# Token energies on token rows, earlier key and value weights, and a reordered tail in a fused embedding, attention and feed-forward kernel

## What was changed

`hidden` now keeps the tokens on partitions: `xT` is the stationary operand and W1 the moving one. VectorE adds b1 (now a row spread over the partitions by a second matmul in `spread_bias`), ScalarE takes the tanh from SBUF, and VectorE multiplies by W2 and sums along the row, one instruction a tile. `energies` is gone from TensorE. The key and value weights are loaded first and the second transposed chunk before the first chunk of rows; the text ids come after the identity. The weights are centred before anything else on VectorE, and tile 0 uses centred weights like the others. `hidden(2)` comes after both transposes of the first chunk, and the ScalarE list still has its tanh ahead of the first evacuation. In the tail the text tile goes first through the copies, transposes and statistics, its columns share one product with those of tile 1, and `residual(0)` comes behind the first numerators.

```diff
...
-RAW_TILES = [0]
...
+Y_ORDER = [2, 0, 1]
+Y_OF = {t: i for i, t in enumerate(Y_ORDER)}
+
+TOK_COLS = [("W1", 256), ("b2", 1)]
+HID = P
...
-ROTATION = [("kv", 0), ("kv", 1), ("kv", 3), ("h", 2), ("h", 3), ("kv", 4), ("kv", 5), ("mean", 1), ("txt", 8),
+ROTATION = [("kv", 0), ("kv", 1), ("kv", 3), ("h", 3), ("kv", 4), ("kv", 5), ("mean", 1), ("txt", 8),
             ("q", 0), ("q", 1), ("kv", 6), ("kv", 7)]
...
-        IMG_COLS, TXT_COLS = slice(0, OWN_IMG), slice(OWN_IMG, N2)
-        p_txt, root_txt = ps[:, R_BANK[0], 0:OWN_TXT], ps[:, R_BANK[1], 0:OWN_TXT]
+        FIRST_COLS, LAST_COLS = slice(0, P), slice(P, N2)
+        p_first, p_last = ps[:, P_BANK, FIRST_COLS], ps[:, R_BANK[2], LAST_COLS]
+        root_first, root_last = ps[:, ROOT_BANK, FIRST_COLS], ps[:, R_BANK[0], LAST_COLS]
...
+            sp.dma_start(kvw[:], kv_w).then_inc(kv_in, 16)
             sp.dma_start(tokw[:], tok_w).then_inc(tok_in, 16)
             load_cols(0)
-            sp.dma_start(kvw[:], kv_w).then_inc(kv_in, 16)
+            load_cols(1)
             load_rows(0)
-            load_cols(1)
             load_rows(1)
...
-            act.dma_start(ids[:], ids_in_dram).then_inc(ids_in, 16)
             act.wait_ge(row_cleared, 1)
             act.dma_start(brow[0:1, :], kv_b).then_inc(row_in, 16)
             act.dma_start(idn[:], ident).then_inc(idn_in, 16)
+            act.dma_start(ids[:], ids_in_dram).then_inc(ids_in, 16)
...
             def spread_bias():
                 act.wait_ge(bias_done, 1)
                 nc.scalar.activation(bkv[:], ps[:, BIAS_BANK, 0:2 * D], ACT.Copy).then_inc(bias_ready, 1)
+                act.wait_ge(bias_done, 2)
+                nc.scalar.activation(btok[:], ps[:, TOK_BANK, 0:2 * HID].rearrange("p (s h) -> p s h", s=2), ACT.Copy).then_inc(bias_ready, 1)
 
             def hidden(c):
-                act.wait_ge(tok_done, c + 1)
-                nc.scalar.activation(hT[:, img_cols(c)], ps[:, hidden_bank(c), 0:CHUNK], ACT.Tanh, bias=b1c).then_inc(tanh_done, 1)
+                act.wait_ge(summed, c + 1)
+                nc.scalar.activation(hid[:, chunk_cols(c), :], hsum[:, chunk_cols(c), :], ACT.Tanh).then_inc(tanh_done, 1)
...
+            copy_y(2)
             copy_y(0)
             copy_y(1)
-            copy_y(2)
+            place_y(2)
             place_y(0)
             place_y(1)
-            place_y(2)
-            copy_p(IMG_COLS, ps[:, P_BANK, IMG_COLS], 1)
-            copy_p(TXT_COLS, p_txt, 2)
+            copy_p(FIRST_COLS, p_first, 1)
+            copy_p(LAST_COLS, p_last, 2)
...
+            def text_ids():
...
+            def add_b1(c):
+
+                cols, tiles = chunk_cols(c), len(CHUNK_TILES[c])
+                dve.wait_ge(bias_ready, 2)
+                dve.wait_ge(tok_done, c + 1)
+                b1 = btok[:, 0:1, :].to_broadcast([P, tiles, HID])
+                nc.vector.tensor_tensor(hsum[:, cols, :], halves(ps[:, hidden_bank(c), 0:CHUNK], tiles), b1, ALU.add).then_inc(summed, 1)
+
             def logits(c):
 
                 cols = chunk_cols(c)
-                dve.wait_ge(energy_done, c + 1)
+                dve.wait_ge(tanh_done, c + 1)
                 dve.wait_ge(tok_in, 16)
-                then(nc.vector.tensor_scalar(lg[:, 0, cols], energy_at(c), b2c, None, ALU.add))
+                for g in CHUNK_TILES[c]:
+                    ins = nc.vector.scalar_tensor_tensor(out=weighted[:], in0=hid[:, g, :], scalar=1.0, in1=btok[:, 1, :],
+                                                         op0=ALU.mult, op1=ALU.mult, accum_out=lg[:, 4, g:g + 1])
+                    then(ins)
+                then(nc.vector.tensor_scalar(lg[:, 0, cols], lg[:, 4, cols], b2c, None, ALU.add))
                 one = lg[:, 0, cols].rearrange("p (t o) -> p t o", o=1)
                 then(nc.vector.tensor_reduce(lg[:, 1, cols], one, AX.X, ALU.max))
                 nc.vector.tensor_tensor(lg[:, 2, cols], lg[:, 0, cols], lg[:, 1, cols], ALU.subtract).then_inc(logit_ready, 1)
...
-            def mean_rows():
-
-                cols = chunk_cols(0)
-                dve.wait_ge(bias_ready, 1)
-                dve.wait_ge(mean_done, 1)
-                then(nc.vector.scalar_tensor_tensor(out=mean_part[:], in0=mv[:, cols, 0], scalar=-float(D), in1=sc[:, cols], op0=ALU.mult, op1=ALU.mult))
-                for g in RAW_TILES:
-                    ins = nc.vector.scalar_tensor_tensor(out=mean_row[:], in0=ps[:, MEAN_BANK, 0:2 * D], scalar=mean_part[:, g:g + 1], in1=bkv[:],
-                                                         op0=ALU.mult, op1=ALU.add)
-                then(ins)
-
             def project(e):
                 kind, g = e
                 dve.wait_ge(proj_done, READY_OF[e])
                 bank = rotation_bank(e)
                 if kind == "kv":
-                    ins = nc.vector.scalar_tensor_tensor(out=kvt[:, g, :], in0=ps[:, bank, 0:2 * D], scalar=sc[:, g:g + 1],
-                                                         in1=mean_row[:] if g in RAW_TILES else bkv[:], op0=ALU.mult, op1=ALU.add)
+                    if g == 0:
+                        dve.wait_ge(bias_ready, 1)
+                    ins = nc.vector.scalar_tensor_tensor(out=kvt[:, g, :], in0=ps[:, bank, 0:2 * D], scalar=sc[:, g:g + 1], in1=bkv[:],
+                                                         op0=ALU.mult, op1=ALU.add)
...
             add_halves(wkv_sum, wkv_raw, kv_in, wkv_added)
+            text_ids()
+            centre(0)
+            centre(1)
+            add_b1(0)
+            image_statistics(0)
             logits(0)
             weights(0)
-            image_statistics(0)
             scales(0)
-            centre(0)
-            centre(1)
+            add_b1(1)
             image_statistics(1)
             scaled(0)
-            mean_rows()
+            project(("kv", 0))
+            project(("kv", 1))
             logits(1)
-            project(("kv", 0))
             weights(1)
             scales(1)
-            project(("kv", 1))
+            add_b1(2)
             scaled(1)
             project(("kv", 2))
             project(("kv", 3))
...
+            add_b1(3)
+            add_halves(wq_sum, wq_raw, qry_in, wq_added)
             logits(3)
-            add_halves(wq_sum, wq_raw, qry_in, wq_added)
             scaled("txt")
...
-            def statistics2(tiles):
-                r, cols = rows2(tiles[0]), slice(tiles[0], tiles[-1] + 1)
-                for t in tiles:
-                    dve.wait_ge(y_copied, t + 1)
-                    ins = nc.vector.bn_stats(st2[r, t, :], y2[r, t, :])
-                then(ins)
-                for t in tiles:
-                    ins = nc.vector.bn_aggr(mv2[r, t, :], st2[r, t, :])
-                then(ins)
-                nc.vector.tensor_scalar(ve2[r, cols], mv2[r, cols, 1], NORM_EPS, None, ALU.add).then_inc(var2_ready, 1)
-
-            statistics2([0, 1])
-            statistics2([2])
+            def statistics2(t):
+                r = rows2(t)
+                dve.wait_ge(y_copied, Y_OF[t] + 1)
+                then(nc.vector.bn_stats(st2[r, t, :], y2[r, t, :]))
+                then(nc.vector.bn_aggr(mv2[r, t, :], st2[r, t, :]))
+                nc.vector.tensor_scalar(ve2[r, t:t + 1], mv2[r, t, 1:2], NORM_EPS, None, ALU.add).then_inc(var2_ready, 1)
+
+            for t in Y_ORDER:
+                statistics2(t)
 
             def scale_p(cols, root, done):
                 dve.wait_ge(p_copied, done)
                 dve.wait_ge(root_done, done)
                 nc.vector.tensor_tensor(pr[:, cols], root, p_raw[:, cols], ALU.mult).then_inc(pr_ready, 1)
 
-            scale_p(IMG_COLS, ps[:, ROOT_BANK, IMG_COLS], 1)
-            scale_p(TXT_COLS, root_txt, 2)
+            scale_p(FIRST_COLS, root_first, 1)
+            scale_p(LAST_COLS, root_last, 2)
...
             def spread_bias():
                 pe.wait_ge(row_in, 16)
-                nc.tensor.matmul(ps[:, BIAS_BANK, 0:2 * D], ones[:], brow[:], start=True, stop=True).then_inc(bias_done, 1)
+                nc.tensor.matmul(ps[:, BIAS_BANK, 0:2 * D], ones[:], brow[:, 0:2 * D], start=True, stop=True).then_inc(bias_done, 1)
+                nc.tensor.matmul(ps[:, TOK_BANK, 0:2 * HID], ones[:], brow[:, 2 * D:2 * D + 2 * HID], start=True, stop=True).then_inc(bias_done, 1)
...
-                for k in range(KD):
-                    ins = nc.tensor.matmul(ps[:, hidden_bank(c), 0:CHUNK], w1[:, k, :], x[:, k, :], start=k == 0, stop=k == KD - 1)
+                for i, g in enumerate(CHUNK_TILES[c]):
+                    for k in range(KD):
+                        ins = nc.tensor.matmul(ps[:, hidden_bank(c), i * HID:(i + 1) * HID], x[:, k, tile_cols(g)], w1[:, k, :], start=k == 0, stop=k == KD - 1)
                 ins.then_inc(tok_done, 1)
-
-            def energies(c):
-                pe.wait_ge(tanh_done, c + 1)
-                if c == 2:
-                    bank_free(("h", c))
-                for g in CHUNK_TILES[c]:
```

(111 more changed lines are left out.)

## What the kernel has to compute

```python
h = tanh(x @ W1 + b1); energy = h @ W2 + b2      # x: 2 x 1 x 1024 x 256, W1: 256 x 128
h = x * softmax(energy)                          # over an axis of length 1
h = concat([h, one_hot(x_txt) @ w])              # 1024 image rows and 32 text rows
# attention with 16 heads of 16 and 64 random features, on the layer norm of h
q, k, v = (split(layernorm(h) @ W.T + b) for W, b in ((Wq, bq), (Wk, bk), (Wv, bv)))
phi = lambda z: (exp(z @ orf.T / 16 ** 0.25 - sum(z * z) / 8) + 1e-6) / 8
out = phi(q) @ (phi(k).T @ v) / (phi(q) @ sum(phi(k)))
h = h + out @ Wo.T + bo
# low-rank feed-forward
h = h + gelu(layernorm(h) @ U1 @ V1 + b1) @ U2 @ V2 + b2
```

## Baseline

| what | value |
|---|---|
| time, median of 3 runs (lowest to highest) | 80.34 us (80.22 to 80.51) |
| time of the profiled execution | 80.4 us |
| its span on the slowest core, core 4 | 78.2 us |
| spans of the eight cores | 76.3 to 78.2 us |
| TensorE busy, matmuls | 70.2 us (90%) |
| VectorE busy | 35.0 us (45%) |
| ScalarE busy | 29.5 us (38%) |
| GpSimd busy | 27.8 us (36%) |
| mean granted TensorE clock, core 4 | 1.000 |
| one scaling of a projected tile into `kvt` (L642) | 748 ns |
| one statistics instruction on a tile (L586) | 417 ns |

### Profiler output for the unedited kernel

One profiled execution on the slowest core, in us unless ns is written; L12 is line 12 of the kernel. 1 busy time (PEld: TensorE's weight loads), 2 busy tenths in 40 slices (PEclk: granted clock), 3 DMA queues, 4 the chain that ended last, 5 costly groups with the idle time before them and its releaser, 6 DMA issues.

```text
span 78.2 us, 1850 instructions; the slowest of 8 cores (76.3 to 78.2 us)
## 1 busy us (share of the span) xinstructions
PE 70.2 (90%) x754; PEld 47.9 (61%) x754; DVE 35.0 (45%) x119; ACT 29.5 (38%) x56; POOL 27.8 (36%) x38
## 2 busy tenths in 40 slices
PE   4999993899997999999899999989998999979870
PEld 4997740655455858566577465767655577966340
DVE  2300359979853277947342032262017875420260
ACT  0703210301615570607313673554554607419300
POOL 7000001200620014049999999996000000880000
DMA  0869879999982000000000000000000000000004
GB/s 0 183 150 260 69 102 304 263 234 289 411 332 97 0 4 8 0 0 0 0 8 0 0 0 0 8 0 4 8 0 0 0 0 0 8 0 0 0 0 138
DMA packets 2810, 5.64 MB, mean 72 GB/s; under 512 B 457, under 2 KB 1233, under 8 KB 2674
## 3 DMA queue, kind: packets, MB, share of 16 engines
q1 hardware_dynamic: 2464, 5.32, 25.5%
q0 software_dynamic: 48, 0.13, 0.6%
q10 hardware_dynamic: 290, 0.07, 0.4%
HBM read 5.25 MB, written 0.27 MB: 71 GB/s over the span
## 4 chain that ended last, share of the span: by engine, by line
PE 65%; DMA 14%; DVE 7%; ACT 5%; issue 3%; SPq 2%; DVEq 0%
DMA xT<-in_xcol 14%; PE ps L859 14%; PE ps L950 8%; PE ps L955 5%; ACT kphi L469 4%; PE ps L1100 3%; PE ps L1151 3%; PE ps L976 3%; PE ps L820 3%; PE ps L875 3%; PE ps L1147 3%; PE ps L1068 3%; PE ps L1044 2%; PE ps L904 2%; PE ps L963 2%
## 5 line engine op out<-in xcount | busy, mean ns | idle before, releaser
L469 ACT ACTIVATE kphi<-ps 128x1024 f32<-128x1024 f32 (+1 forms) x9 | 9.2, 1026 | 14.4 <-PE ps L955 14.4
L859 PE MATMUL ps<-wkv,xT 128*128 128x512 f32 x28 | 13.6, 606 | 0.0
L362 POOL TENSOR_TENSOR rs<-vw,mhalf 128x2 f32<-128x2 f32 (+1 forms) x5 | 3.4, 670 | 27.8 <-DVE vw L618 27.8
L379 POOL TENSOR_TENSOR ksum<-ksum,kphi 128x1024 f32<-128x1024 f32 (+1 forms) x5 | 11.1, 2229 | 0.6
L642 DVE SCALAR_TENSOR_TENSOR kvt<-ps,sc,bkv 128x512 f32<-128x512 f32 x7 | 5.2, 748 | 7.7 <-PE ps L859 6.6
L801 PE MATMUL ps<-ones 128*128 128x128 f32 x34 | 6.6, 368 | 1.0 <-POOL ones L346 1.0
L801 PEld LDWEIGHTS ps<-ones 128*128 128x128 f32 x34 | 6.4, 280 | 1.5 <-POOL ones L346 1.0
L859 PEld LDWEIGHTS ps<-wkv,xT 128*128 128x128 f32 x28 | 4.9, 190 | 3.8 <-issue 3.5
L950 PE MATMUL ps<-orf,ks 32*128 32x128 f32 x128 | 5.8, 295 | 1.1 <-ACT kphi L469 0.6
L950 PEld LDWEIGHTS ps<-orf,ks 32*128 32x128 f32 x128 | 4.3, 185 | 3.7 <-issue 1.8
L411 POOL TENSOR_TENSOR rs<-ve,mhalf 128x2 f32<-128x2 f32 (+1 forms) x2 | 1.2, 631 | 12.7 <-DVE ve L772 12.7
(11 more groups left out here) (139 smaller groups left out, 115.5 us busy)
## 6 DMA issues: line engine op xcount, KB each, us to landing
restw<-in_rest_w SPq DMA_DIRECT2D x1, 1220.0 KB, 10.2
xT<-in_xcol SPq DMA_DIRECT2D x4, 256.0 KB, 8.9
xh<-in_xrow SPq DMA_DIRECT2D x4, 256.0 KB, 9.1
kvw<-in_kv_w SPq DMA_DIRECT2D x1, 512.0 KB, 6.5
qryw<-in_qry_w SPq DMA_DIRECT2D x1, 384.0 KB, 9.1
outw<-in_out_w SPq DMA_DIRECT2D x1, 384.0 KB, 8.3
out<-res SPq DMA_DIRECT2D x2, 128.0 KB
tokw<-in_tok_w SPq DMA_DIRECT2D x1, 129.5 KB, 2.6
```

Source lines behind the costliest of these rows:

```text
L362: nc.gpsimd.tensor_tensor(rs[:, cols], vw[:, 1, cols], mhalf[:, cols], ALU.pow).then_inc(rstd_ready, 1)
L379: nc.gpsimd.tensor_tensor(ksum[0:r], a, kphi[0:r, slot(g), :, :, 0:P], ALU.add).then_inc(ksum_ready, 2 if before == 1 else 1)
L469: nc.scalar.activation(by_pair, ps[0:r, S_BANK:S_BANK + PPH, 0:KD * P].rearrange("p j (k m) -> p j k m", k=KD), ACT.Exp).then_inc(phi_read ...
L859: ins = nc.tensor.matmul(ps[:, rotation_bank(e), 0:2 * D], halves(xT_chunk(CHUNK_OF[g]))[:, k, tile_cols(g)], w[:, k, :], start=k == 0, st ...
```

## On the chip

New time over old: 1.074, so slower.

| | before | after |
|---|---|---|
| time, median | 80.43 us (4 runs, 80.22 to 81.90) | 86.23 us (4 runs, 85.77 to 86.97) |
| ratio, after to before | | 1.074, 95% interval 1.064 to 1.084 |
| span of the profiled execution, slowest core | 78.2 us | 84.9 us |
| spans of the eight cores | 76.3 to 78.2 us | 81.2 to 84.9 us |

A forecast was written before the change was run, and what follows sets the result against it. The slowest core was taken as bound by loads until the first key exp at 23.62 us, then by TensorE's list. Terms +1.8 - 0.9 + 0.4 = +1.3 us gave 81.6 us, with 79.8 to 82.8 for 8 in 10.

The forecast's parts named there:

- The longer list of VectorE at the start: Before the first key exp: chunk 0 rows queue later, VectorE does more; 12.5 us against 9.7, likelier +1.8 us, else 2.8.
- the late core: Slowest core, waiting on loads before the first key exp (second transposed chunk landed at 13.9 us); forecast sum +1.3 us.
- The energy products: Behind the first key exp: two energy products, 0.54 and 0.34 us, leave TensorE's list; -0.9 us.
- The tail: In the tail the first residual (0.43 us) moves from idle time into TensorE's full stretch; about +0.4 us.
- text first and the statistics tile by tile: In the tail: the text tile going first about pays for the serial statistics.
- The way to faster: Before the first exp: new order makes every core's loads early, leaving -0.9 + 0.4 us; 79.6 us; faster 0.27.

## Afterwards

### Why the prediction was wrong

**The main cause.** The prediction said 81.6 us and the kernel takes 86.23. The transfer of the text ids (0.5 KB) is now issued behind the bias row and the identity, and VectorE's instructions on them stand ahead of the centring of the weights. On the slowest core the ids were issued at 2.60 us and landed 9.7 us later, VectorE waited 7.43 us for them, TensorE idled 4.67 us, and its clock fell. With the ids issued first again and all else of the change kept, the ratio to the kernel before was 1.017 (0.9985 to 1.036), which on 80.43 us is 81.8, against 1.074 (1.064 to 1.084): 5.7 of the 7.4 points are this one order. That the kernel would be slower was right, but not for the reason given.

**The step that failed.** The sum had a term for the rows of chunk 0 that go back in the queue, and none for the ids that go back in theirs. It took the centring of the weights as done before the rows landed, and so did the description of the change, by which it comes "before anything else on VectorE". In the diff `text_ids()` stands ahead of the centring, which began at 10.5 to 13.5 us, on every core only after the ids were in. The transfer had looked harmless, as it landed in 2.4 us before, when it was the first issued. On the page of after, the issues (kind, size, us to landing) read:

```profile
idn<-in_ident ACTq DMA_DIRECT2D x1, 64.0 KB, 8.1
...
ids<-in_ids ACTq DMA_DIRECT2D x1, 0.5 KB, 9.7
```

The identity was issued at 2.20 us and so landed at 10.3, the ids at 12.3, on the same queue and behind it. The Trainium skill, "DMA: Bandwidth & Descriptors", section "Queues, rings and completion order", says that on each DMA engine descriptors are consumed in ring order, though a later one may finish its write first; the order of these two landings agrees with the ring order. The same late order in the kernel before cost it only 1.4% (ratio 1.014, 1.003 to 1.026). There VectorE waited at most 2.3 us for the ids, as the weights that it needs first landed at 6.9 to 8.8 us instead of 4.2 to 5.6, and tile 0 was projected with raw weights meanwhile. So the full cost needs other parts of the change too, the earlier weights or all projections behind the centring; no run tells which.

**The clock.** The prediction had no term for it. After 4.67 us without work the clock granted to TensorE was 0.58 on average in the next 6.4 us (1.2 GHz for most of it, by the page's slices of 0.5, and 2.4 GHz at the end), and four projection products took 6.37 us where 3.4 to 3.7 is their time at the full clock. On core 3 they took 5.40 us behind an idle time of 2.19 us. With 16 idle products put into the wait the projections took 3.6 to 3.7 us on all cores and the ratio fell to 1.056 (1.047 to 1.064), roughly a third of what the ids cost. That fits the Trainium skill, "TensorE: Matmul & The Clock Gate", Part 1, by which the array's clock is gated by how busy it was and has a full and a half rate.

**The longer list of VectorE at the start: the size was off.** Predicted: 12.5 us from the rows of chunk 0 to the first key exp, and with rows at 12.9 us +1.8 us on the late core. With the ids issued first, the way from the first statistics to the exp was 11.9 to 12.6 us on the eight cores, so that length was right. But the statistics started at 9.75 to 11.41 us, not 12.9, and the slowest first exp was at 23.81 us against 23.62 before: +0.2 us. That is one execution. In another, of the same kernel with only the first residual and the second numerators of the tail moved back, the rows reached core 0 at 12.67 us and the exp came at 26.07, as TensorE waited 3.86 us for VectorE ahead of the first transposes and ran the next projection at a clock of 0.50. So the late rows of the prediction do occur; how much oftener than in the kernel before, no run shows.

**The energy products: right that they leave, wrong that the time falls.** Predicted: -0.9 us. From the first key exp to the key sums the time is 31.28 us against 31.22. TensorE now waits 1.1 us for VectorE ahead of the transposes of tile 5, where it waited 0.2 us for centred query weights before, which is the 0.9 us. With that wait taken away by scaling tile 5 earlier, TensorE waited 1.6 us for GpSimd's key sums instead and the stretch was 32.3 us. GpSimd's sums ended 31.0 us after the first exp in the changed kernel and 30.4 us after it before, as VectorE handed GpSimd the last chunk's work later (11.2 us after the first exp, before 10.7); TensorE needs the sums at 31.3 us, so little could be gained there.

**The tail: right in kind, too small.** Predicted: +0.4 us, as the first residual moves out of idle time. It was +0.72 us to the first up product and nothing behind it that stands out from the spread of the cores (8.91 to 9.23 us before, 8.92 to 9.09 after). With the residual and the second numerators put back the stretch fell by 0.67 us (14.44 against 15.12); text first and the statistics tile by tile came out even, as predicted.

**The way to faster** (every core with early loads, 79.6 us) didn't come: even with the ids early, nothing was gained ahead of the first exp. Its sum does not come out either: 80.34 us less 0.5 and less the 1 to 2 us of the late core is 77.8 to 78.8 us by the terms as stated, not 79.6.

Of the 1.7% left with the ids early, the tail is 0.7 us, about 0.9%; the interval of that ratio reaches down to no difference, so the rest is not told apart from nothing. That 1.7% lies so near the forecast 1.6% (81.6 against 80.34) is luck: the terms were forecast as +1.8, -0.9 and +0.4 us and measured as +0.2, +0.1 and +0.7.

### What to carry to other kernels

When a change moves a transfer or the instructions that wait for it, follow the smallest ones too: read from the trace when it was issued, what goes ahead of it on its queue, and what stands behind its first use on an engine that works in order. A wait on TensorE can cost twice, once as idle time and once in the half clock behind it. And before 0.9 us is booked for work taken off TensorE, look at how far behind its list the other engines end: here a wait for VectorE took all of it, and GpSimd's sums were ready only 0.3 us before TensorE needed them.

### What the runs showed of the hardware

- A transfer of 0.5 KB took 2.4 us when issued first and 9.7 us when issued 1.9 us later, while the DMA engines were busy with the weights and rows (share 0.72 in the first 9.1 us, 0.97 in the next 4.7).
- TensorE's clock fell behind idle times as short as 2.19 us (core 3; four projections 5.40 us), and in the run with tile 5 scaled earlier it fell in the tail on two cores only: from the key sums to the first up product core 1 took 17.89 us and core 6 16.49, six others 14.91, with the same instructions. The windows of core 1 (us, PE busy, granted clock, DMA share, GB/s):

```profile
50.00:55.00 5.00, 3.27 (x86) 0.93 0.01 2
55.00:60.00 5.00, 5.00 (x52) 0.50 0.01 3
60.00:65.00 5.00, 4.47 (x55) 0.89 0.00 0
```

  In the same stretches core 0, with 3.25 us busy in the first, kept 1.00 throughout. So behind the same wait of TensorE for GpSimd (1.6 us on cores 0, 1 and 6) one core lost some 3 us and most cores nothing; what decides between them these traces do not show.
- Multiplying by W2 and summing along the row took VectorE 0.29 us a tile and 0.08 us for the read of the sum, 0.33 us from one tile to the next.
